# A two-layer attention and feed-forward kernel: another order of masks, LoRA inputs and reload in the feed-forward, another arithmetic in the threshold search

## The diff under test

- Search: four steps stay as they are. Then the found bits become a floating value `low`, and the exponent's weight is taken from it; the other 11 steps form the candidates as `unit * over + start_at`, one fused instruction, and update `low`, `unit` and `start_at` behind the counts.
- Entry: both sides of `lora_a(3)` go before the masks' transposes and in front of the spread. The first group's first masks (16 rows) are turned apart, copied to `hot2`, and repeated 16 times by two float32 matmuls with a constant `spread` (16 KB, a new DMA into `spr`) into banks 0 and 1, where `masked(0)` reads them. The DRAM route stays for the rest.
- Next group's LoRA inputs: `masked` at the end of chunk 5, `low_r` by one part at the ends of chunks 6 and 7.
- Reload: masks for the LoRA inputs in chunk 2, `r_s` in chunk 3 behind its weights, `xf_s` in four parts of 512 KB in chunks 4, 5, 7 and 8, second masks in chunk 6.
- End: the last chunk's low parts `hl` on VectorE; the last weighting in two halves of 256 tokens, each folded in when it is ready.
- All 11 chunks of a group are written out; there is no loop.

```diff
@@ -176,6 +178,8 @@
         rs2, rs1 = place(W_AT + 9216, ("rs2", [P, 2, GTOK], F32), ("rs1", [P, 2, GTOK], F32))
+        spr, = place(CT_AT + 64512, ("spr", [2 * FE, 2 * P], F32))
+        hot2, = place(W_AT + 1024 + 4096, ("hot2", [2 * FE, GTOK], F32))
         rs0, = place(W_AT + 19456, ("rs0", [P, 2, GTOK], F32))
...
@@ -355,16 +359,8 @@
+            for c in range(CHUNKS):
                 slot(i, c, (i + c) % 2, (CHUNKS * i + c) // 2)
...
@@ -421,11 +417,13 @@
                 sp.wait_ge(xfl_ready, GROUP * g + GROUP)
+                if g == 0:
+                    sp.dma_start(spr[:, :], spread).then_inc(lw_in, 16)
                 sp.dma_start(xf_s[g], f(xf[:, g, :, :, :]).rearrange("p a k n -> p (a k n)")).then_inc(xf_spilled, 16)
...
                 sp.dma_start(r_s[g], r_made[g][:, :, :].rearrange("p a n -> p (a n)")).then_inc(r_spilled, 16)
-            sp.wait_ge(hot_ready, 1)
+            sp.wait_ge(hot_ready, 2)
             for j in range(GROUP):
...
@@ -437,28 +435,29 @@
             masks(0, 2, mkz_in)
...
                     load(n, u, c)
...
+                if c == 2:
+                    if i > 0:
+                        out_rows(i - 1)
+                    if i < GROUPS - 1:
+                        sp.wait_ge(rf_ready, 2 * i + 2)
+                        masks(i + 1, 0, mka_in)
+                if c == 3 and i in (1, 2):
                     if i == 1:
...
                     sp.dma_start(r_used[i + 1][:, :, :].rearrange("p a n -> p (a n)"), r_s[i - 1]).then_inc(r_in, 16)
...
+                if c == 6 and i > 0:
+                    masks(i, 2, mkz_in)
+                if c in (4, 5, 7, 8) and i in (1, 2):
+                    part = slice((4, 5, 7, 8).index(c) * KB // 2 * GTOK, ((4, 5, 7, 8).index(c) + 1) * KB // 2 * GTOK)
+                    sp.dma_start(f(xf[:, ORDER[i - 1], :, :, :]).rearrange("p a k n -> p (a k n)")[:, part],
+                                 xf_s[i - 1][:, part]).then_inc(xf_in, 16)
...
@@ -588,7 +587,7 @@
                     cut_gu(n + 1, 1 - u)
-                for s in range(3):
+                for s in range(0 if n == GROUPS * CHUNKS - 1 else 3):
                     pool.wait_ge(hh_ready, 3 * n + s + 1)
...
@@ -896,18 +895,21 @@
                     act.activation(hh[:, u, s, :], hf[:, s, :], ACT.Copy).then_inc(hh_ready, 1)
-                    if i == 0 and is_chunk(c, 0) and s < 2:
-                        keep_a(3, s)
                 if i > 0 and is_chunk(c, 0):
                     high_z(i - 1)
-                if i < GROUPS - 1 and is_chunk(c, CHUNKS - 2):
+                if i < GROUPS - 1 and c == 5:
                     high_r(i + 1)
+            keep_a(3, 0)
+            keep_a(3, 1)
             high_r(0)
...
                 chunks(act, i, slot)
-            high_z(GROUPS - 1)
+            for v in range(2):
+                act.wait_ge(z_vec, raised(z_vec) + 2 * GROUPS + 2 * v)
+                act.activation(zh[:, v * GTOK // 2:(v + 1) * GTOK // 2], zf[:, 0, v * GTOK // 2:(v + 1) * GTOK // 2], ACT.Copy)\
+                    .then_inc(zh_ready, 1)
...
@@ -1233,17 +1235,28 @@
             lora_a(2, 1)
+            lora_a(3, 0)
             pe.wait_ge(r_vec, R_STEPS)
+            for j in range(GROUP):
+                at = (GROUP * ORDER[0] + j) * 4 * FE
+                mm = pe.transpose(banks[0:2 * FE, 5, j * P:(j + 1) * P], rt8[:, at:at + 2 * FE], ident)
+            mm.then_inc(hot_turned, 1)
             for g in range(GROUPS):
...
             mm.then_inc(hot_turned, 1)
+            lora_a(3, 1)
+            pe.wait_ge(hot_ready, 1)
+            pe.wait_ge(lw_in, 80)
+            for q in range(2):
+                pe.wait_ge(ra_copied, 2 * 2 + q + 1)
+                pe.matmul(banks[:, q, :], spr[:, q * P:(q + 1) * P], hot2[:, :], start=True, stop=True).then_inc(hot_turned, 1)
...
                 if is_chunk(c, 0) and i >= 2:
-                    pe.wait_ge(xf_in, 16 * (i - 1))
+                    pe.wait_ge(xf_in, 64 * (i - 1))
                 at = ORDER[i % 2]
...
@@ -1297,15 +1310,15 @@
                 for j in range(GROUP):
+                    if i == GROUPS - 1 and j == 2:
+                        pe.wait_ge(zl_ready, i + 2)
                     product(pe, banks[:, j, :], zh[:, j * P:(j + 1) * P], zl[:, j * P:(j + 1) * P],
...
                 if i == 0 and is_chunk(c, 0):
-                    lora_a(3, 0)
                     lora(i, c, u, 0)
-                    lora_a(3, 1)
                     lora(i, c, u, 1)
...
@@ -1437,24 +1450,64 @@
+            n_bit = [0]
+            def small(ins):
+                n_bit[0] += 1
+                ins.then_inc(bit_vec, 1)
+            def settled():
+                dve.wait_ge(bit_vec, raised(bit_vec) + n_bit[0])
+            def count(i, at_least):
+                settled()
...
+                    ins = dve.tensor_scalar(junk[:, c, :], st_[:, :], at_least[:, c:c + 1], None, ALU.is_ge, ALU.add,
...
+            def met_by(i):
...
+                small(dve.tensor_scalar(met[:, 0:3], banks[:, 1, 0:3], CAPACITY - 0.5, None, ALU.is_ge, ALU.add,
+                                        accum_out=over[:, :]))
+                settled()
+            for i in range(BIT_STEPS):
+                small(dve.tensor_tensor(pre[:, 1:4], pre[:, 0:1].to_broadcast([P, 3]), bitc[:, 3 * i:3 * i + 3], ALU.bitwise_or))
+                count(i, f(pre[:, 1:4]))
+                met_by(i)
+                small(dve.tensor_tensor(pre[:, 4:5], over[:, :], bitc[:, 3 * i:3 * i + 1], ALU.mult))
+                settled()
+                small(dve.tensor_tensor(pre[:, 0:1], pre[:, 0:1], pre[:, 4:5], ALU.bitwise_or))
+                settled()
+            low, times, unit, start_at, tried = vs[:, 0:1], vs[:, 1:4], vs[:, 4:5], vs[:, 5:8], vs[:, 8:11]
+            small(dve.tensor_copy(low, f(pre[:, 0:1])))
+            small(dve.tensor_tensor(vs[:, 1:2].bitcast(I32), pre[:, 0:1], bitc[:, 3 * STEPS:], ALU.bitwise_and))
+            settled()
+            small(dve.tensor_scalar(vs[:, 2:3], vs[:, 1:2], 2.0, None, ALU.mult))
+            small(dve.tensor_scalar(vs[:, 3:4], vs[:, 1:2], 3.0, None, ALU.mult))
+            settled()
+            def weight(i):
+                return 2.0 ** (BITS - 2 - 2 * i - 23)
+            for i in range(BIT_STEPS, STEPS):
+                if i == BIT_STEPS:
+                    small(dve.scalar_tensor_tensor(tried, times, weight(i), low.to_broadcast([P, 3]), ALU.mult, ALU.add))
+                else:
+                    small(dve.scalar_tensor_tensor(tried, unit.to_broadcast([P, 3]), over[:, 0:1], start_at, ALU.mult, ALU.add))
+                count(i, tried)
+                if i > BIT_STEPS:
+                    small(dve.scalar_tensor_tensor(low, unit, over[:, 0:1], low, ALU.mult, ALU.add))
+                    settled()
+                small(dve.tensor_scalar(unit, times[:, 0:1], weight(i), None, ALU.mult))
+                if i + 1 < STEPS:
+                    small(dve.scalar_tensor_tensor(start_at, times, weight(i + 1), low.to_broadcast([P, 3]), ALU.mult, ALU.add))
+                met_by(i)
+            small(dve.scalar_tensor_tensor(low, unit, over[:, 0:1], low, ALU.mult, ALU.add))
+            settled()
+            thr = low
...
@@ -1668,23 +1721,28 @@
             dve.wait_ge(hot_turned, 1)
+            dve.tensor_copy(hot2[:, :], banks[0:2 * FE, 5, :]).then_inc(hot_ready, 1)
+            dve.wait_ge(hot_turned, 2)
             dve.tensor_copy(hot[:, :], banks[:, 4, :]).then_inc(hot_ready, 1)
...
             def masked(i):
...
+                if i > 0:
+                    dve.wait_ge(mka_in, 32 * i)
                 if i < 2:
...
                 for q in range(2):
...
+                    if i == 0:
+                        dve.wait_ge(hot_turned, q + 3)
+                    mask = banks[:, q, :] if i == 0 else mk[:, q, :]
+                    dve.tensor_tensor(rf[:, q, :], r_used[i][:, 0, :], mask, ALU.mult)
+                    dve.tensor_tensor(rf[:, 2 + q, :], r_used[i][:, 1, :], mask, ALU.mult).then_inc(rf_ready, 1)
+            def low_r(i, q):
+                dve.wait_ge(rh_ready, 2 * i + q + 1)
+                dve.tensor_tensor(rhl[:, i % 2, 1, q:4:2, :], rf[:, q:4:2, :], f(rhl[:, i % 2, 0, q:4:2, :]), ALU.subtract)\
+                    .then_inc(rl_ready, 1)
...
@@ -1714,24 +1772,48 @@
                     dve.tensor_tensor(hf[:, s, :], banks[:, 7, :], silu[:, s % 2, :], ALU.mult).then_inc(mul_done, 1)
+                    if n == GROUPS * CHUNKS - 1:
+                        dve.wait_ge(hh_ready, 3 * n + s + 1)
+                        dve.tensor_tensor(hl[:, u, s, :], hf[:, s, :], f(hh[:, u, s, :]), ALU.subtract)\
+                            .then_inc(hl_ready[s], 1)
                     if s == 0:
...
                             cut_gu(n + 1, half + (1 if u == 1 else 0), 1 - u)
...
                         if i > 0 and is_chunk(c, 1):
...
                     weigh_z(i - 1)
...
+                if i < GROUPS - 1 and c == 5:
```

(75 more changed lines are left out.)

20 lines of the change are left out of this document (1 added, 19 removed).

## The computation

```
x = x + conv_attention(ctx, ctx, layernorm(x))
x = x + expert_choice_ffn(layernorm(x))     # each of 16 experts takes the 128 tokens of its highest gate
x = x + retention(layernorm(x), ctx, ctx)
x = x + lora_ffn(layernorm(x))
```

```
gate_base = xf @ Wg.T; up_base = xf @ Wu.T              # 512 -> 1408
base_out  = silu(gate_base) * up_base @ Wd.T
expert_w  = weights of the top 2 of 8 LoRA experts (softmax router)
for each expert e:
    h = silu(gate_base + xf@Ag_e.T@Bg_e.T*2) * (up_base + xf@Au_e.T@Bu_e.T*2)
    acc += (h @ Ad_e.T @ Bd_e.T * 2) * we
out = base_out + acc
```

## Baseline

| | |
|---|---|
| Time, median of three runs | 1193.99 us (1191.93 to 1199.41) |
| Time of the profiled execution | 1195.12 us |
| Its span, first to last instruction | 1193.3 us |
| TensorE busy (matmuls) | 1080.3 us, 91% |
| VectorE, ScalarE, GpSimd busy | 619.0, 440.1, 592.8 us |
| Mean granted TensorE clock | 0.954 of 2.4 GHz |
| The search | 266 to 306 us |
| The feed-forward's chunks | 588.8 to 1182 us |

### Its profile

The page is one execution under the profiler, slowest core; times in us unless marked ns, Lnnn a source line. Parts: engine busy times, 40 slices in busy tenths (PEclk is TensorE's granted clock), DMA queues, the critical chain, the costliest instruction groups (busy, mean ns, idle before and its releaser), DMA issues. The chain is left out here.

```text
span 1193.3 us, 14045 instructions
## 1 busy us (share of the span) xinstructions
PE 1080.3 (91%) x4916; PEld 871.0 (73%) x4916; DVE 619.0 (52%) x1024; ACT 440.1 (37%) x802; POOL 592.8 (50%) x405
## 2 busy tenths in 40 slices
PE   5799996789889958999979999979999799999997
PEld 4677775655678846877668887868878688788886
DVE  5499999747855566647342225422254222542222
ACT  5454452541374544336232323322332232323231
POOL 1589984110122212312056776556765567657763
PEclk9899998888989978999989999989999899999999
DMA  8212220000000111003132222432124321242210
GB/s 301 94 53 62 53 55 17 1 1 1 1 36 1 57 45 63 0 1 159 33 113 82 84 69 84 145 126 99 66 70 141 147 99 66 70 131 85 69 63 36
DMA packets 23926, 85.85 MB, mean 72 GB/s; under 512 B 3072, under 2 KB 3712, under 8 KB 22848
## 3 DMA queue, kind: packets, MB, share of 16 engines
q1 hardware_dynamic: 21760, 80.96, 20.3%
q10 hardware_dynamic: 2112, 4.19, 1.0%
HBM read 75.36 MB, written 9.78 MB: 71 GB/s over the span
## 5 line engine op out<-in xcount | busy, mean ns | idle before, releaser
L1716 DVE TENSOR_TENSOR hf<-banks,silu 128x512 f32<-128x512 f32 x132 | 91.3, 691 | 333.4 <-PE banks L313 333.1
L583 POOL TENSOR_TENSOR gul<-wst,guh 128x1280 fp32r<-128x1280 f32 x44 | 132.5, 3011 | 170.0 <-DVE guh L1619 163.7
L593 POOL TENSOR_TENSOR hl<-hf,hh 128x512 fp32r<-128x512 f32 x132 | 180.0, 1391 | 20.6 <-ACT hh L898 20.6
L898 ACT ACTIVATE hh<-hf 128x512 fp32r<-128x512 f32 x132 | 83.6, 633 | 218.7 <-DVE hf L1716 218.7
L937 PE MATMUL banks<-kv,strip 128*128 128x288 f32 x640 | 156.8, 409 | 4.1 <-POOL kv L492 4.1
L937 PEld LDWEIGHTS banks<-kv,strip 128*128 128x128 f32 x640 | 122.5, 192 | 38.4 <-issue 4.4
L896 ACT ACTIVATE silu<-banks 128x512 f32<-128x512 f32 x132 | 78.9, 597 | 167.8 <-PE banks L313 167.6
L311 PE MATMUL banks<-xf,guh 128*128 128x512 f32 x352 | 138.3, 393 | 0.1
L312 PE MATMUL banks<-xf,guh 128*128 128x512 f32 x352 | 137.9, 392 | 0.0
L313 PE MATMUL banks<-xf,gul 128*128 128x512 f32 x352 | 137.9, 392 | 0.0
L526 POOL TENSOR_TENSOR rstd<-vare,mhalf 128x2 f32<-128x2 f32 x24 | 20.2, 842 | 152.7 <-DVE vare L1385 152.7
(11 more groups left out here) (259 smaller groups left out, 2289.8 us busy)
## 6 DMA issues: line engine op xcount, KB each, us to landing
wst<-in_chunk_w SPq DMA_DIRECT2D x44, 960.0 KB, 4.7
strip<-toep SPq DMA_DIRECT2D x32, 256.0 KB, 3.2
xres<-in_x ACTq DMA_DIRECT2D x4, 1024.0 KB, 13.5
cin<-in_ctx SPq DMA_DIRECT2D x16, 256.0 KB, 5.3
xf_s<-xf SPq DMA_DIRECT2D x2, 2048.0 KB, 6.3
mk<-hot_s SPq DMA_DIRECT2D x16, 256.0 KB
out<-xres SPq DMA_DIRECT2D x16, 256.0 KB, 2.1
xf<-xf_s SPq DMA_DIRECT2D x2, 2048.0 KB, 14.8
```

The source lines that it names most:

```text
L583: pool.tensor_tensor(gul[:, u, :], wst[:, u, 0:GU_W], f(guh[:, u, :]), ALU.subtract).then_inc(gul_ready, 1)
L593: pool.tensor_tensor(hl[:, u, s, :], hf[:, s, :], f(hh[:, u, s, :]), ALU.subtract)\
L898: act.activation(hh[:, u, s, :], hf[:, s, :], ACT.Copy).then_inc(hh_ready, 1)
L1716: dve.tensor_tensor(hf[:, s, :], banks[:, 7, :], silu[:, s % 2, :], ALU.mult).then_inc(mul_done, 1)
```

## On the chip

New time over old: 0.9645, so faster.

The changed kernel takes **1153.49 us** (median; 1152.26 to 1154.32) against 1194.39 (1191.93 to 1199.41) for the kernel before, a ratio of 0.9645 [0.9611, 0.9678]. The profiled execution took 1154.15 us, its span is 1152.3. Forecast were 1155 and a range of 1150 to 1166.

What follows compares the result with a forecast made beforehand. TensorE was taken to set the feed-forward's pace, leaving only a few holes to win. Search 2.7, entry 7.4, seams 11.1, reload 18.0 and end 0.8 sum to 40.0 off 1195.1: forecast 1155 us, own range 1151 to 1161, with rivals 1150 to 1166.

Steps and rivals of the forecast that it cites:

- Seams and reload: Group seams and third chunks of groups 1 and 2: moving low parts wins 11.1 us, moving reads behind weights 18.0.
- the rival of colliding low parts: Chunks 6 and 7: low parts wait out GpSimd's three, 1.3 us late six times, 10 us back, 1165; chance 7%.
- The margin of chunk 3's weights: Reload: chunk 3's weights, behind only result rows and two masks, would be next to come late, some 3 us of margin.
- The rival of late weights: Reload: parts, masks and rows crowd SP's queue and chunks wait for weights; 9 us come back, 1164; chance 9%.
- Entry: From the last unwaiting LoRA matmul to the second chunk: 18.6 in place of 26.92 us, less clock risk, 7.4 won.
- Search: Floating steps drop two VectorE links, small updates priced at 0; net 2.7 us won, bounds 2.0 to 3.6.
- End: Last weighting in halves, last low parts on VectorE: shorter TensorE wait for folded `z`, 0.8 us won, bounds 0 to 1.5.
- At nothing: Unrolled chunks, the small `spread` read and ScalarE's LoRA copies before the first chunk were each counted as 0.
- The rival on the other side: Unrolled chunks: straight code stalls TensorE for its instructions; at 2.2 us per chunk the time is 1208; chance 2%.

Runs made afterwards that it cites:

- whole_c2: Changed kernel with the reload as one 2048 KB read at its old place, chunk 2, ahead of chunk 3's weights, LoRA read beside it, second masks in chunk 6: 1164.94 us.
- end_old: Changed kernel with the old end: the last chunk's low parts `hl` on GpSimd and the last weighting undivided; 1153.03 us.
- b_unroll: Kernel before the change with all 11 chunks of a group written out and nothing else changed; 1194.16 us, ratio 0.9989.
- after: The changed kernel itself, with the whole change and no further edit; 1153.49 us, ratio 0.9645 to the kernel before.
- low_end: Changed kernel with mask products at the end of chunk 8 and one low part each at the ends of chunks 9 and 10; 1152.33 us.

## Review

### Why the prediction was right, step by step

- **Seams and reload**, 29.1 predicted, 29.13 measured over the chunks. The reasoning that a row's excess is the whole loss of its hole held to the hundredth, clock included, for the execution that the rows are from; in others a seam was 14.9 or 16.5 us. The cover for the low parts was there (1.98 us used, 2.70 idle behind it), so the rival of colliding low parts falls. Its price had stood on three `hl` to wait out; the low part took 0.76 more, and the cast behind it 1.07.
- **The cause named for the reload was only half of it.** The 2048 KB read ahead of the weights was taken for the whole 18.0; `whole_c2` gives 9.0 for it and the LoRA read. The other half hung on the second pair of masks ahead in the same queue, as group 3 of the kernel before shows (9.7 us to land, 5.1 without the masks). The sum did not suffer, since the change moves both.
- **The margin of chunk 3's weights was luck.** Some 3 us were forecast, on the ground that group 3 of the kernel before has the same order and no wait. Group 3 had 0.25 us of room there (landing at 1073.71, cut at 1073.96), and the changed kernel has 0.6 and 0.3. The rival of late weights was missed by tenths of a us.
- **Entry**, 7.4 predicted, 8.2 measured (26.92 to 18.74 us). The matmuls up to the end of the base took 14.05 (584.90 to 598.95) in place of 13.4, the chain behind it 4.69 in place of 5.2. The 0.9 set aside for a fallen clock was not spent: the granted clock is 1.00 throughout.
- **Search**, 2.7 predicted, 2.5 measured (1.8 to 3.7 by the other traces, one of each kernel); 2.235 us a step for 2.2 and 2.3 in turn. The updates at 0 held, barely: they end where the next step starts. The step with the switch takes 3.06 (277.83 to 280.89), 0.50 over the 2.56 of before, as counted.
- **End**, 0.8 predicted with bounds of 0 to 1.5, 2.22 measured: the mis-sized term. The halves are worth 0.77, by `end_old`. Most of the rest is the clock in the fold's 12 matmuls, which take 3.93 us from the first start to the last before and 2.65 after: before, the granted clock fell from 2.4 to 1.2 GHz within them, after it stayed. The row of their later part before, with the columns as above:

```profile
1186.98:1189.97 2.99, 2.99 (x8) 1.98 (x6) 1.69 (x3) 0.00 (x0) 0.00 (x0) 0.50 0.46 175
```

That is luck and not the change's doing: of the three kernels with the old end two fell (before, `b_unroll`) and `end_old` did not, and `whole_c2` fell with the new end and the same wait of 2.77. TensorE of `whole_c2`:

```profile
1153.39 0.60 PE L315 MATMUL banks<-lwh,zh 128*128 128x512 f32 x1 [2.77 <-DVE zl L1808]
1153.79 0.63 PE L316 MATMUL banks<-lwl,zh 128*128 128x512 f32 x1
1154.21 0.63 PE L317 MATMUL banks<-lwh,zl 128*128 128x512 f32 x1
...
1157.60 0.40 PE L317 MATMUL banks<-lwh,zl 128*128 128x512 f32 x1
```

From the first to the last matmul these take 4.21 us, in the changed kernel 2.65 (1146.10 to 1148.75). Of the eleven kernels with the new end, six end in 19.8 to 19.9 us and five in 21.2 to 21.4. Moving `hl` of the last chunk to VectorE earned nothing: from its first product to the last matmul of `down` it is 10.45 us with it (1132.49 to 1142.94) and in `end_old` (1130.12 to 1140.57).
- **At nothing**: unrolling, shown by `b_unroll`. The rival on the other side, straight code that stalls, falls with it.

### What to carry to other kernels

Where one engine is busy for 110 of 110 us, list the stretches that are longer than their neighbours and take each excess whole, idle time and lowered clock together; here it came back to the hundredth when the cause was gone. A read that nobody needs soon belongs behind the next load that somebody does: here its 2048 KB then cost nothing, in one piece or in four. But price everything else ahead of that load too: two mask reads of 256 KB made it 4.6 us later. Read from the trace when such a load lands and when it is used; that a wait is absent does not tell how near it is. Work for an engine with slack goes behind its last product on the path: which chunk the low parts stood in made no difference, both together between two products cost 9.6 to 11.1 us.

### What the runs showed of the hardware

- The search starts at 264.5 to 268.0 us in the changed kernel and its variants, with the same instructions ahead of it. In `after` the granted clock from 30 to 90 us was 0.91, in `low_end` 0.97 (first count matmul at 267.96 and 264.53). A difference of 3 us between two executions can thus arise before the edited code runs; the stretches of the trace tell such variants apart, and the medians do not.
- The same idle time ahead of the same matmuls was followed by a fallen clock in some executions and by none in others: 2.4 us at the seams (1.5 to 1.6 us of loss or nothing) and 2.77 ahead of the fold (1.4 to 1.6 or nothing).
- Two reads of 256 KB, in which each row of DRAM goes to 16 partitions, made the 960 KB load behind them on the queue land 9.1 and 9.7 us after its issue, where it took 4.7 to 7.5 behind the result rows alone (group 3, chunk 3).
- A float32 matmul with 16 rows of contraction and 512 columns took as long as four of the others: the spread's pair took 1.91 us (591.47 to 593.38, recorded as four), so 0.96 each, where a matmul of the chunks takes 0.227. The estimate had been 1.7 from a matmul of 288 columns.
